# Multiplying a block of zeros on TensorE during both layer norms of a quarter

### What does this kernel compute?

```python
x = conv_attention(x)                 # 1x1 convs, 2x2 max pools, softmax over 64 pooled places, residual
t = tokens(x)                         # 16 x 256 tokens of 64 channels
t = t + attention(layernorm(t))       # 8 sequences' worth of causal attention, 4 heads
t = t + moe(layernorm(t))             # graph attention over 262144 edges scores 4 experts,
                                      # the best 2 of them are mixed per token
...
def _ln_t(v, eps=1e-05):
    m = jnp.mean(v, axis=-1, keepdims=True)
    s = jnp.var(v, axis=-1, keepdims=True)
    return (v - m) / jnp.sqrt(s + eps)
```

### What does the change do?

TensorE multiplies a 128x128 bf16 block of zeros with the bf16 identity as weights and adds the product to columns 128 to 255 of bank 7. In the first norm of a quarter it does so 16 times before it waits for the second sum of the norm (`var_ready`) and 16 times after it; in the second norm 16 and 24 times. The waits for the variance are new on TensorE; those for `ln_ready` stay. GpSimd clears the block of zeros at the start.

```diff
+        nought = sb("nought", [P, P], BF16)
...
+            g.memset(nought[:, :], 0.0)
...
+            def keep_awake(n):
+                for _ in range(n):
+                    mm(bank(7)[:, P:2 * P], identb[:, :], nought[:, :], start=False, stop=False, skip_group_check=True)
...
                     expert(q - 1, 2)
                 else:
                     hist_pair(next(pairs))
+                keep_awake(16)
+                pe.wait_ge(var_ready, 2 * q + 1)
+                keep_awake(16)
                 pe.wait_ge(ln_ready, 2 * q + 1)
                 transposes(cen).then_inc(ln_t_raw, 1)
...
                 hist_pair(next(pairs))
+                keep_awake(16)
+                pe.wait_ge(var_ready, 2 * q + 2)
+                keep_awake(24)
                 pe.wait_ge(ln_ready, 2 * q + 2)
                 transposes(cen2[:, :, :, :].rearrange("p t s c -> p t (s c)"), P).then_inc(ln_t_raw, 1)
```

### What does the profiler show before the change?

One profiled execution on the slowest core, in us unless ns is written; L12 is line 12 of the kernel. 1 busy time (PEld: TensorE's weight loads), 2 busy tenths in 40 slices (PEclk: granted clock), 3 DMA queues, 4 the chain that ended last, 5 costly groups with the idle time before them and its releaser, 6 DMA issues.

```text
span 720.5 us, 9213 instructions
## 1 busy us (share of the span) xinstructions
PE 557.3 (77%) x3262; PEld 402.5 (56%) x3262; DVE 525.9 (73%) x922; ACT 225.9 (31%) x502; POOL 194.2 (27%) x218
## 2 busy tenths in 40 slices
PE   0569768698976989769797675777878798889767
PEld 0356547564656546456364664666656677767443
DVE  5672999678457684486854778999999488988744
ACT  0123335163560645615465120101110111111453
POOL 4200000000000000000000057777777777775000
PEclk9995886575795777966899566889988679999969
DMA  4000000000000000000000011111111111111002
GB/s 153 0 15 0 2 1 1 5 6 11 1 1 4 1 15 0 0 0 5 0 0 0 0 11 8 9 9 8 8 8 9 8 9 8 8 8 7 1 0 59
DMA packets 15961, 7.21 MB, mean 10 GB/s; under 512 B 10434, under 2 KB 15682, under 8 KB 15682
## 3 DMA queue, kind: packets, MB, share of 16 engines
q0 software_dynamic: 6144, 1.98, 4.4%
q1 hardware_dynamic: 9794, 4.93, 2.6%
HBM read 5.52 MB, written 1.38 MB: 10 GB/s over the span
## 4 chain that ended last, share of the span: by engine, by line
PE 36%; DVE 33%; issue 16%; ACT 7%; POOL 5%; DMA 1%; DVEq 1%; POOLq 0%; ACTq 0%
DVE onehot L997 6%; PE psum L418 4%; PE psum L511 4%; POOL rows L401 3%; ACT area L777 3%; PE psum L546 3%; PE psum L425 2%; PE psum L638 2%; PE psum L449 2%; DVE larger L1241 2%; PE psum L584 2%; DVE top L1226 2%; DVE dvals L1163 2%; PE psum L516 2%; PE psum L466 2%
## 5 line engine op out<-in xcount | busy, mean ns | idle before, releaser
L401 POOL DMA_INDIRECT rows<-gat_rows,index x192 | 181.8, 947 | 61.5 <-issue 59.7
L638 PE MATMUL psum<-area,wide 128*128 128x320 f32 x384 | 120.9, 473 | 0.0
L638 PEld LDWEIGHTS psum<-area,wide 128*128 128x128 f32 x384 | 79.8, 214 | 32.3 <-issue 9.2
L803 ACT ACTIVATE oh_pt<-psum 128x1024 f32<-128x1024 f32 x28 | 28.6, 1023 | 216.4 <-PE psum L611 216.4
L387 POOL PARTITION_ALL_REDUCE abound<-amax x1 | 0.4, 370 | 292.6 <-DVE amax L1127 292.6
L611 PE MATMUL psum<-ident,wide 128*128 128x128 f32 x224 | 39.7, 335 | 43.9 <-DVE wide L1150 43.9
L1234 DVE TENSOR_TENSOR area<-oh_t,psum 128x2560 f32<-128x2560 f32 x24 | 67.7, 2821 | 4.3 <-DVE psum L1229 4.3
L418 PEld LDWEIGHTS psum<-onehot 128*128 128x128 bf16 x640 | 58.6, 135 | 11.6 <-issue 7.0
L418 PE MATMUL psum<-onehot 128*128 128x128 bf16 x640 | 62.4, 284 | 3.3 <-DVE onehot L997 3.3
L777 ACT ACTIVATE area<-psum,npeak 128x256 f32<-128x256 f32 (+1 forms) x128 | 52.0, 420 | 39.2 <-DVE npeak L1079 39.2
L618 PEld LDWEIGHTS psum<-dst_vals,oh_pt 128*128 128x128 f32 x416 | 55.1, 208 | 9.4 <-ACT oh_pt L803 5.9
(11 more groups left out here) (230 smaller groups left out, 940.3 us busy)
## 6 DMA issues: line engine op xcount, KB each, us to landing
rows<-gat_rows,index POOLq DMA_INDIRECT x192, 2.4
raw<-in_edge_index SPq DMA_DIRECT2D x2, 1024.0 KB, 6.1
wide<-in_x SPq DMA_DIRECT2D x4, 256.0 KB, 3.5
out<-area SPq DMA_DIRECT2D x8, 128.0 KB, 2.4
gat_rows<-node SPq DMA_DIRECT2D x4, 80.0 KB, 3.1
w<-in_w SPq DMA_DIRECT2D x2, 128.0 KB
wp<-in_wp SPq DMA_DIRECT2D x4, 4.0 KB
conv_w<-in_h_wT SPq DMA_DIRECT2D x1, 8.0 KB
```

The lines of the kernel that those rows point to most:

```text
L401: g.indirect_dma_start(out=rows[s][:, j, 0:ROW], out_offset=None, in_=table, in_offset=bass.IndirectOffsetOnAxis(ap=index[s][:, j:j + 1], ...
L638: ins = mm(bank(4 + b)[:, 0:SUMS], oh_p[s][:, j, :], spread[s % 2][:, j, :, :].rearrange("p t v -> p (t v)"), start=False, stop=False, ski ...
```

### What were the times without the change?

| what | value |
|---|---|
| time, median of three runs | 724.39 us |
| the profiled execution's own time | 722.22 us |
| its span | 720.5 us |
| PE busy | 557.3 us (77%) |
| DVE busy | 525.9 us (73%) |
| ACT busy | 225.9 us (31%) |
| chain that ended last: PE, DVE, issue, ACT | 36%, 33%, 16%, 7% |
| the three looped quarters, by the start of their convolution | 139.5, 234.5, 326.9 us, the last ends at 414.4 us |
| mean granted clock of TensorE in these three | 0.73, 0.76, 0.77 of full speed |

### What was predicted before the run?

TensorE was taken to be on the chain that ended last around each norm, its cost set by its granted clock. First norms (about 22 and 2 us) and second norms (11 us) gave 35 us, cut to 22: 702 us, range 684 to 720.

### What happened to the run time?

The kernel now needs 3.0% less time.

The changed kernel takes 698.82 us (median of four runs, 698.57 to 699.71) against 721.3 us of the kernel before (716.39 to 724.43 in the same comparison): a ratio of 0.9702, 95% interval 0.9663 to 0.974. The profiled execution took 699.71 us with a span of 698.0 us.

The account below looks back on a forecast made before the run.

Parts of the forecast that it names:

- What the zeros cost: In the waits of each norm: 16 products take 1.07 us at full speed, 32 about 2.1, 40 about 2.7, mostly wait.
- The danger that was named: Products behind the variance at half speed end 0.4 and 0.8 us late: about 5 us, 729 us; slower by over 1% 0.06.
- The second norms: Transposes (1.94 us) and products behind them (3.59 us) about halve: 2.8 us per second norm, times four 11 us.
- the size of a first norm: First norm's transposes to attention's row maxima: up to 7.3 us, about 22 us over three quarters, 2 us in the fourth.
- something that would take a part back: The histogram and VectorE were expected to take some of the gain back, within the step from 35 to 22 us.
- a poor yardstick: From first norm's transposes to attention's row maxima, the fourth quarter's 17.6 us was set against the second's 24.9 us.
- Another missed step: Over all norms: the clock holds in about two of three, since gaps of 1 to 2 us stay in the waits.
- too large a discount on all norms: The 35 us gain was cut to 22 us for norms where the clock drops and for histogram and VectorE.

### Why the forecast of 702 us was right, and which of its steps missed

**The main cause is the clock, and it is shown.** The products of zeros in the two waits keep TensorE at full speed (or return it there), so the work right behind each norm runs at 2.4 instead of 1.2 GHz. With the new waits and no products the kernel took 721.37 us, a ratio of 0.9995 (0.9959 to 1.003) to the kernel before; with the products 698.82 us, a ratio of 0.9702 (0.9663 to 0.974). The rows show the same: behind the second quarter's second norm the transposes took 1.06 instead of 1.94 us and the 16 products for the node features 1.96 instead of 3.59 us. The Trainium skill, page "TensorE: Matmul & The Clock Gate", section "What's actually happening", says that the throttled state is the default, that activity releases the throttle, and that there are two states, 1.2 and 2.4 GHz. The trace agrees on the two levels, and on the activity at the norms: the granted clock stood at 1.00 in 150.2 to 162.0 us of the changed kernel, over the second quarter's first norm and the products behind it. It does not bear out that activity alone releases it: from 170 to 181 us TensorE was busy 10.99 of 11.00 us, and the granted clock was 0.50.

**What the zeros cost was priced well.** They were expected to take 1.07 us for 16, as the histogram's products do; they took 1.06 and 1.07 us at full speed. They should end before the wait does, which held in six of eight norms. The danger that was named, products at half speed that end after the normalised tile is ready, came true in part in two first norms: in the first quarter the 32 products took 2.74 instead of 2.1 us, the tile was ready at 49.47 us and the transposes began at 50.43 us (49.59 and 49.74 us before), and in the fourth 16 products took 1.89 us and pushed the transposes 0.4 us behind the tile. It cost about 1 us in all, not 5.

**The second norms came out as forecast.** Four times 2.8 us, 11 us, was expected; the stretch behind them shrank by 12.1 us in all, and with the products in the second norms alone the kernel took 707.75 us, 12.5 us less than the 720.25 us of the kernel before. The part beyond the transposes and the node products is the histogram behind them, 2.64 instead of 3.60 us in the second quarter.

**The step that missed is the size of a first norm.** It was put at 7.3 us in quarters like the second, from the fourth quarter's run of the same work, and at about 22 us over the first three. The price was read from the stretch up to the third unit's row maxima of attention; from VectorE's scaling of the normalised tile to there the first three gave 5.7, 4.2 and 4.3 us and the fourth lost 0.4. Up to the first unit's row maxima they gave 5.2, 2.7 and 1.6 us, the fourth 0.1. With the products in the first norms alone the kernel took 709.2 us, 11.05 us less than before. The price took the stretch for TensorE's alone; VectorE entered the forecast only as something that would take a part back, without a figure of its own. VectorE makes list rounds there, each of which finds eight largest keys and strikes them out, three in the second and third quarter. In the kernel before it had ended them and waited 2.93 and 1.82 us for TensorE; in the changed kernel the first row maxima began 0.21 us after the last of them, so 2.7 and 1.6 us were all that could be won up to there. With those rounds moved away the stretch fell from 14.53 to 10.11 us in the second quarter and from 14.52 to 9.65 us in the third, near the 10.46 us of the first quarter, which has none. The fourth quarter was a poor yardstick, since it has two such rounds and its clock had come back by itself. The clock also did not last: it fell again in the first scores, at 162 us in the second quarter, and in the first three quarters the histogram's 32 products behind them took 3.59 us, as at half speed before. Up to the first row maxima of the second quarter that was not the limit, as it fell in the same place with the rounds moved away; what it costs behind them was not tested, and why it falls there stays open.

**Another missed step hid this.** The clock was expected to hold in two norms of three. All eight had transposes at or near full speed, seven of them at 1.03 to 1.07 us and the fourth quarter's first at 1.62 us. Too high a price for the first norms and too large a discount on all norms cancelled: 35 us were discounted to 22, and 22.5 us were measured. That the two errors nearly balanced was luck. The forecast of the time was right; the sum behind it was not right term by term.

**What was gained beyond the norms and what was lost.** Each set paid for its own norm: 11.05 and 12.5 us alone, 22.5 us together. In the second quarter the stretch from the pooling to the scaling of the first norm is 2.9 us shorter (19.32 instead of 22.23 us), with a mean granted clock of 0.91 instead of 0.77 in it; with the products in the second norms alone it is 19.32 us too. That the clock which the second norm left up reaches so far is not certain, though: with the same products and the list rounds moved away the stretch took 20.65 us, and with the waits alone 20.66 us. And 2.7 us went back after the quarters. In the profiled execution the last sums of the edge loop, 16 products, took 6.40 us instead of 4.47, behind a wait of 3.00 us in which the clock fell. That stretch took 304.7 to 307.4 us over the profiled executions of the kernel before, the changed one and those with a part of the change, and 307.0 us with the new waits but no products; the 2.7 us are therefore not put down to the change.

### What carries over to other kernels?

Where TensorE stands on the critical chain right behind a wait of a few us and the granted clock falls there, cheap products into unused PSUM columns can pay although they compute nothing: 40 of them, 2.6 us of time that was idle anyway, gave 3 us per second norm. Price such a change by the work behind the wait up to the next step of another engine that is already late, not by a faster sibling stage: here VectorE had waited only 2.93 and 1.82 us for TensorE behind two of the first norms, and 11 of the 24 us that were forecast for the four, before the discount, came out. Split the products around an event in the middle of the wait, so that neither part ends after it, and count them at half speed too.

### What was not expected of the hardware?

- The products of zeros also bring the clock back where it had fallen: with them in the second norm alone, 40 began at half speed (3.36 us for what takes about 2.6) and the transposes behind them took 1.06 us.
- A busy TensorE and a full clock are two things: in the changed kernel it was busy 10.99 of 11.00 us from 170 to 181 us, with a granted clock of 0.50 throughout.
- The same work with the same products comes out either way. The fourth quarter's first norm was followed by 11.6 us to the first row maxima in the kernel before and by 17.2 us with nothing but the waits added, though neither has products of zeros. The kernel before took 717.47 to 727.28 us over the runs beside the experiments, and the changed kernel 698.57 to 699.71 us over its four.
